# A two-layer decoder: attention scores and first-pass products issued as four products over 32 columns of the array

**Trace summary.** The page is one execution under the profiler, slowest core; times in us unless marked ns, Lnnn a source line. Parts: engine busy times, 40 slices in busy tenths (PEclk is TensorE's granted clock), DMA queues, the critical chain, the costliest instruction groups (busy, mean ns, idle before and its releaser), DMA issues.

```text
span 2282.2 us, 31517 instructions
## 1 busy us (share of the span) xinstructions
PE 1917.5 (84%) x9728; PEld 822.9 (36%) x9729; DVE 1104.6 (48%) x1481; ACT 953.2 (42%) x1663; POOL 263.3 (12%) x215
## 2 busy tenths in 40 slices
PE   6799969999799675859999999999998449999980
PEld 2334423333244232323333333333332336666650
DVE  4662258775211415348777677677761301111115
ACT  3331237667311424324676577567676102112220
POOL 5042010000200203110000000000001230000005
PEclk9899979999899797968999999999999569999995
DMA  9011141001000003250000000000001710000003
GB/s 334 22 41 34 15 102 29 27 28 38 23 0 0 5 0 45 31 124 8 9 15 9 9 16 8 9 9 15 1 2 41 302 59 27 28 28 28 28 25 110
DMA packets 64104, 96.04 MB, mean 42 GB/s; under 512 B 11504, under 2 KB 56752, under 8 KB 62074
## 3 DMA queue, kind: packets, MB, share of 16 engines
q1 hardware_dynamic: 60922, 86.21, 13.1%
q0 software_dynamic: 3072, 8.39, 1.2%
HBM read 65.20 MB, written 28.97 MB: 41 GB/s over the span
## 4 chain that ended last, share of the span: by engine, by line
PE 56%; issue 7%; DVE 4%; ACT 2%; POOL 2%; DMA 1%; SPq 1%; DVEq 0%; ACTq 0%; POOLq 0%
PE ps L1159 10%; PE ps L1117 9%; PE ps L517 9%; PE ps L1807 8%; PE ps L1183 8%; PE ps L1822 5%; PE ps L1464 2%; DVE arena L1316 2%; PE ps L441 1%; PE ps L1218 1%; POOL arena L1921 1%; PE ps L1815 1%; DMA qparts<-arena 1%; ACT arena L1875 1%; PE ps L1801 1%
## 5 line engine op out<-in xcount | busy, mean ns | idle before, releaser
L1265 ACT ACTIVATE arena<-ps 128x512 f32<-128x512 f32 x1088 | 596.3, 598 | 281.1 <-PE ps L1183 280.7
L1316 DVE TENSOR_REDUCE arena<-ps 128x1 f32<-128x802 f32 (+1 forms) x512 | 498.0, 990 | 144.4 <-PE ps L1117 135.0
L517 PE MATMUL ps<-arena 128*128 (+1 forms) x832 | 383.2, 621 | 73.5 <-DVE arena L1605 23.2
L1117 PE MATMUL ps<-arena 97*128 97x401 bf16 (+2 forms) x1280 | 351.9, 358 | 47.4 <-DVE arena L1316 18.8
L1183 PE MATMUL ps<-arena 100*128 100x512 bf16 x1088 | 374.6, 386 | 5.4 <-issue 4.8
L1159 PE MATMUL ps<-arena 128*32 128x256 f32 x4352 | 348.9, 393 | 0.6 <-ACT arena L1265 0.3
L517 PEld LDWEIGHTS ps<-arena 128*128 128x128 f32 x832 | 164.1, 199 | 291.6 <-issue 291.6
L1807 PE MATMUL ps<-arena 128*128 x608 | 198.9, 470 | 29.2 <-ACT arena L1875 29.2
L1117 PEld LDWEIGHTS ps<-arena 97*128 97x128 bf16 x1280 | 96.1, 99 | 252.3 <-issue 123.5
L2002 DVE TENSOR_TENSOR arena<-ps,arena 128x352 f32<-128x352 f32 x76 | 40.0, 526 | 269.6 <-ACT arena L1882 197.5
L1313 DVE TENSOR_REDUCE arena<-ps 128x2 f32<-128x1024 f32 x128 | 154.5, 1221 | 27.7 <-PE ps L1117 27.2
(11 more groups left out here) (187 smaller groups left out, 1452.1 us busy)
## 6 DMA issues: line engine op xcount, KB each, us to landing
arena<-in_experts_w SPq DMA_DIRECT2D x8, 2176.0 KB, 17.6
arena<-qparts SPq DMA_DIRECT2D x192, 64.0 KB, 2.3
qparts<-arena SPq DMA_DIRECT2D x48, 128.0 KB, 2.0
rows_in<-arena SPq DMA_DIRECT2D x1, 5120.0 KB, 34.4
arena<-in_ctxT SPq DMA_DIRECT2D x3, 1664.0 KB, 8.7
kparts<-arena SPq DMA_DIRECT2D x24, 208.0 KB, 2.4
arena<-kparts SPq DMA_DIRECT2D x12, 416.0 KB, 14.6
arena<-rows_in SPq DMA_DIRECT2D x38, 128.0 KB, 2.1
```

The lines of the kernel that those rows point to most:

```text
L517: ins = eng.matmul(out, w[:, k, m * P:(m + 1) * P], x[:, k, tok(c)], start=k == 0, stop=k == ktiles - 1)
L1117: ins = eng.matmul(slot_banks(s_static)[:, x, 0:n_keys], Qst[0:97, ring, heads[x], q * P:(q + 1) * P], Kst[0:97, at_head(ring * HG + heads ...
L1265: eng.activation(probs[:, keys_of(u, kt) % 2, h, :], ring_bank(r), ACT.Exp, bias=0.0).then_inc(ring_read.sem, 1)
L1316: eng.tensor_reduce(MX[:, par, heads[0] * QT + q, n % 2:n % 2 + 1], got, AX.XY, ALU.max).then_inc(slot_free.sem, 1)
```

**Old kernel.**

- time, median of 3 runs: 2282.25 us (2282.08 to 2285.61)
- span of the profiled execution: 2282.2 us
- TensorE matmul busy: 1917.5 us (84%), 9728 records
- TensorE weight load busy: 822.9 us (36%), 9729 records
- VectorE busy: 1104.6 us (48%)
- ScalarE busy: 953.2 us (42%)
- matmul records of scores (L1183): 1088, mean 386 ns
- matmul records of the first pass (L1117): 1280, mean 358 ns
- matmul records of values (L1159): 4352 (two for each f32 product), mean 393 ns

**Computes.**

```python
scores = jnp.einsum('bhsd,bhed->bhse', q, k) * att_scale
scores = jnp.where(mask == 0, -jnp.inf, scores)      # layer 0 only
attn = jax.nn.softmax(scores, axis=-1)
out = jnp.einsum('bhse,bhed->bhsd', attn, v)
```

**Change tried.** Each score product, and each first-pass product, which used 128 columns of the array, is issued as four products with 32 columns of the stationary operand each, writing 32 partitions of the same bank. The moving operand is the same for all four. The semaphore is raised by the last one.

```diff
                     for x in range(2):
                         at, n_keys = cut[x]
-                        ins = eng.matmul(slot_banks(s_static)[:, x, 0:n_keys],
-                                         Qst[0:97, ring, heads[x], q * P:(q + 1) * P],
-                                         Kst[0:97, at_head(ring * HG + heads[x]), at:at + n_keys], start=True, stop=True)
+                        for j in range(0, P, 32):
+                            ins = eng.matmul(slot_banks(s_static)[j:j + 32, x, 0:n_keys],
+                                             Qst[0:97, ring, heads[x], q * P + j:q * P + j + 32],
+                                             Kst[0:97, at_head(ring * HG + heads[x]), at:at + n_keys], start=True,
+                                             stop=True)
                     ins.then_inc(slot_full.sem, 1)
...
-                            eng.matmul(ring_bank(r), Kst[0:ROWS, at_head(g * HG + h), kt * P:(kt + 1) * P],
-                                       Qst[0:ROWS, g, h, :], start=True, stop=True).then_inc(ring_full.sem, 1)
+                            for j in range(0, P, 32):
+                                ins = eng.matmul(ring_bank(r)[j:j + 32],
+                                                 Kst[0:ROWS, at_head(g * HG + h), kt * P + j:kt * P + j + 32],
+                                                 Qst[0:ROWS, g, h, :], start=True, stop=True)
+                            ins.then_inc(ring_full.sem, 1)
```

**Predicted.** TensorE was taken to set the pace where the change acts; 131 us of removed width changes, less 14 us for those that stay and 28 us for other engines, gave 89 us, so 2194 us, range 2150 to 2250 us.

**After the run.** Change in run time: -4.3%.

| | before | after |
|---|---|---|
| time, median | 2282.35 us (2282.08 to 2285.61, 4 runs) | 2185.16 us (2181.04 to 2188.96, 4 runs) |
| ratio, 95% interval | | 0.9566 [0.9553, 0.9579] |
| span of the profiled execution | 2282.2 us | 2182.4 us |
| TensorE matmul busy, records | 1917.5 us, 9728 | 1814.0 us, 16832 |
| VectorE busy | 1104.6 us | 1100.5 us |

The kernel is 97.2 us faster. The span is 99.8 us shorter and TensorE's busy time 103.5 us shorter, while the other engines did what they did before. Five source lines were added, so L1117 is L1118 after, L1159 is L1161, L1183 is L1186, L1265 is L1270, L1316 is L1321.

What follows compares the result with a forecast made beforehand.

Steps and rivals of the forecast that it cites:

- The price of the changes: Around value blocks on TensorE: 0.14 us behind and 0.10 us ahead of each of 544 blocks, 131 us removed.
- Four 32-column products: Split scores and first-pass products: four run side by side, take as long as the one replaced, loads hidden.
- The rival, that the streams of bf16 rows go only two at a time: Scores and first-pass products each cost about 0.2 us more, 474 us in all, ending near 2620 us; slower given 0.11.
- The changes of width that stay: Denominators, output products and turned maxima, now between 32-column products: some 0.45 us for each of 32 units, 14 us lost.
- What the other engines take back: VectorE's first-pass maxima and ScalarE's exponentials are close behind TensorE: 25 to 30 us of the gain lost.
- Units with first-pass work: There TensorE would be about as long as VectorE, whose 512 maxima last 990 ns each; part of 25 to 30 us.
- The last units: There ScalarE takes over from TensorE, its exponentials about 0.6 us each; part of the 25 to 30 us lost.
- the sum of 89 us: Whole kernel: net gain forecast as 131 - 14 - 28 us, ending near 2194 us.
- The first term: Width changes around 544 value blocks on TensorE, 0.24 us each: 131 us saved.
- the last: Loss to VectorE and ScalarE being close behind TensorE: 25 to 30 us, entered in the sum as 28.

**Why the prediction was right.**

The main cause: in the attentions TensorE lost time whenever it changed between products over 128 columns and products over 32. It did so around nearly every one of 544 value blocks, and paid 138 ns behind a block (a step of 572 against 434 ns, in 515 places) and 90 ns ahead of it (309 against 219 ns, in 540 places), 120 us in all. With scores, first-pass products and value products all over 32 columns those changes are gone. The kernel went from 2282.35 to 2185.16 us; 2194 was forecast, with 2150 to 2250 as range. That it is the change of width and not the narrow product is shown by the halves: with only the scores split the kernel took 2296.6 us and with only the first-pass products 2344.2 us, both slower than before, since then other neighbours differ. And with every product at its old shape, but the two value blocks of a key tile next to each other, it took 2248.7 us, 36 us less. Nor is it the type or the rows of the products, which change at the same places in both kernels (scores and first-pass products are bf16 over 100 and 97 rows, value products f32 over 128): with the widths alike a value block steps in 434 ns although a bf16 product follows, as it does when another value block follows (eight value records spanned 0.64 us and sixteen 1.07, so 0.43 us for the second block).

The Trainium skill, "TensorEngine Tiling (Array Packing)", section Tiling Modes, Key Properties, says: "Changing tiling mode (not just tile) drains the TensorE". The trace agrees in that each such change costs time, 228 ns for going over and back; what the array does in that time it does not show. It agrees for 64 columns too: with scores and first-pass products as two over 64, value blocks at 32 took 569 ns, as before, and the kernel 2305.0 us.

Point by point:

- The price of the changes, forecast at 131 us from 0.24 us for each of 544 blocks: right in kind, 120 us by the medians. Most of the 11 us between them are 0.01 us of rounding per block and the 25 blocks ahead of a denominator, an output product or a turned maximum, whose step was 569 to 572 ns before and hardly shortened.
- Four 32-column products were to run side by side and take as long as the one they replace. They do: 219 to 220 ns for four scores against 218 to 226 ns for one where no width changed. The rival, that the streams of bf16 rows go only two at a time (2620 us), is out. The Trainium skill, "TensorE: Matmul & The Clock Gate", Part 3, Measured speedup vs the span model, gives a measured speedup of 2.38 times for three column tiles with 512 moving columns. No run here packs three tiles or times one tile by itself, so the two can't be compared as ratios; in this case's trace four column tiles with 512 moving columns step in 219 ns, the time of one full-width score.
- The changes of width that stay, around the denominators, output products and turned maxima, were put at 14 us; by the medians these three cost about 9 us more than before. Some of them existed before: a denominator behind a value block already paid. Another 5 us the forecast did not name: the full-width projections of the values stand between first-pass items ahead of the first unit, and there 17 groups of them step in 1065 ns where they took 869, and the item ahead of each in 456 where it took 355. So 14 us is right in size, by an omission that made up for an excess. With denominators and output products over 32 columns too the kernel took 2184.4 us against 2189.1 us beside it, a difference that the spread of the changed kernel's own runs (2181.0 to 2191.4 us) covers.
- What the other engines take back was put at 25 to 30 us. The attentions became 101.0 us shorter (263.4 to 244.6 and 746.3 to 664.1 us). To the 120 us come 6 us by slightly shorter steps of first-pass items and of the scores ahead of them (345 against 353 ns, 220 against 226 ns) and about 7 us of clock (in the last section); 9 and 5 go off for the widths. That is 119, so about 18 us were taken back, a remainder. The recorded starts show some 13 of them: 70 first-pass items start 54 to 56 ns after the end of a VectorE maximum and are 4.1 us late in all, where none was before; 26 scores start 53 or 54 ns after the end of an exponential and are 5.6 us late, against 6 and 1.4 us before, 18 of the 26 in the last units; ten steps behind a value block, nine of them in the narrow attention, grew by 4.2 us, and what held most of them was not settled; and the waits at the two loop boundaries grew by 1.0 us. The forecast had a wrong picture of where. Units with first-pass work were to become about as long as VectorE's work; TensorE stayed ahead of it, busy 35.7 us of 36.8 against VectorE's 32.1, and such a unit gives back about 0.3 us. The last units, without a first pass, are now ScalarE's, as forecast: it is busy 36.47 of 37.00 us there, and TensorE is idle 1.2 us where it had no idle time.

So the mechanism and the sign held, and the sum of 89 us was 8 us short of the measured 97, and 12 short of the 101 us of the attentions. The first term was 11 us too large and the last some 10 us too large, and 13 us were missing: the clock's 7 and the 6 of the slightly shorter steps. That the forecast lands so near owes something to these offsetting each other.

**What to carry to other kernels.**

Read the step of a product from start to start, sorted by what stands behind it: if the same product takes longer only next to products of another column width, the width changes are the cost. Then either give all neighbours one width (four products over 32 columns took no longer than one over 128 here, at four times the instructions) or bring products of one width together; half of such a change can be worse than none, since it may only move the border. Check first that the stage is TensorE's, and how far the next engine is: here VectorE at 87% of its stretch and ScalarE at 99% are the nearest. Bringing products of one width together moves other work too: with the two value blocks of a key tile side by side 62 us were expected and 36 came, since TensorE then waited 18 us more for VectorE and 10 us more for ScalarE.

**What the runs showed of the hardware.**

- 64 columns next to 32 cost as much as 128 next to 32 (a value block 569 ns against 572). A turned maximum, recorded as 128*16, steps to a score over 128 columns in 109 ns and to one over 32 columns in 201 ns, so it steps like full-width work and not like narrow work: moving its neighbours to 32 columns made it dearer.
- The weight loads of four 32-column products are recorded while the products ahead of them run, and 7104 more matmuls with as many loads cost no visible time in a stream, though instruction traffic doubled (1.08 to 2.18 MB). Only the wait of TensorE at the two loop boundaries inside the wide attention grew: 2.30 and 2.47 us before, 2.73 and 3.00 us after, ended by nothing that the profile shows.
- TensorE's clock may fall at those boundaries. Before, after waits of 2.30 and 2.47 us in an otherwise busy stream, it ran two stretches of 6.8 us there at 1.2 GHz instead of 2.4 (granted clock 0.50 from 1276.9 to 1283.6 us and from 1457.8 to 1464.5); in the profiled execution of the changed kernel, with waits of 2.73 and 3.00 us, there was none (1.00), in its repetition one of 3.4 us, and with denominators and output products split 3.4 and 6.8 us. The steps at half clock are nearly twice as long, as this timeline of before shows:

```profile
1277.43 0.60 PE L1183 MATMUL ps<-arena 100*128 100x512 bf16 x1 [2.30 <-issue]
1277.83 0.87 PE L1117 MATMUL ps<-arena 97*128 97x400 bf16 x2
1278.50 1.06 PE L1183 MATMUL ps<-arena 100*128 100x512 bf16 x2
1279.49 1.08 PE L1159 MATMUL ps<-arena 128*32 128x256 f32 x8
```

  A value block steps in 1.01 us there. The two stretches, 13.7 us, cost about 7 us, and whether they come differs from one run of a kernel to the next.
